# Mixtures handled two batches at a time: a schedule change on one core

**Trace summary.** One profiled execution on the slowest core, in us unless ns is written; L12 is line 12 of the kernel. 1 busy time (PEld: TensorE's weight loads), 2 busy tenths in 40 slices (PEclk: granted clock), 3 DMA queues, 4 the chain that ended last, 5 costly groups with the idle time before them and its releaser, 6 DMA issues.

```text
span 108.9 us, 1951 instructions
## 1 busy us (share of the span) xinstructions
PE 102.8 (94%) x592; PEld 87.5 (80%) x592; DVE 86.3 (79%) x295; ACT 58.7 (54%) x149; POOL 54.1 (50%) x79
## 2 busy tenths in 40 slices
PE   3996999999999999999999999999999999999970
PEld 3994778788989988867898888887778888888950
DVE  0177699999998799999799996987389986867850
ACT  4063759475354548754599579855363344352520
POOL 3004998899999999920999799600000000000000
PEclk9999999999999999999999999999999999999996
DMA  2956999638847433011000000000000111011022
GB/s 75 291 173 155 276 369 328 192 95 196 278 143 225 156 121 100 0 44 53 6 3 0 0 0 0 0 0 0 0 0 8 46 48 48 0 51 26 23 75 75
DMA packets 10956, 10.02 MB, mean 92 GB/s; under 512 B 1306, under 2 KB 10946, under 8 KB 10946
## 3 DMA queue, kind: packets, MB, share of 16 engines
q1 hardware_dynamic: 9570, 8.85, 27.4%
q10 hardware_dynamic: 1376, 1.05, 3.4%
HBM read 8.82 MB, written 1.07 MB: 91 GB/s over the span
## 4 chain that ended last, share of the span: by engine, by line
PE 83%; DMA 12%; SPq 1%; DVE 1%; issue 0%
PE ring L896 13%; PE ring L804 13%; PE ring L898 13%; PE ring L897 13%; PE red L828 10%; PE ring L805 6%; DMA toep_t<-kpad_dram 6%; DMA kpad_dram<-mix_t 4%; DMA dcol<-in_L_xattn_D 2%; PE zbank L943 2%; PE zbank L944 2%; PE zbank L945 2%; PE obank L910 1%; PE ring L927 1%; PE red L853 1%; PE red L840 1%
## 5 line engine op out<-in xcount | busy, mean ns | idle before, releaser
L1182 DVE SCALAR_TENSOR_TENSOR mix_t<-ring,ctxT_t,mix_t 128x256 f32<-128x256 f32 x52 | 24.8, 483 | 5.3 <-ACT ring L638 3.7
L638 ACT ACTIVATE ring<-ring 128x512 f32<-128x512 f32 (+1 forms) x32 | 18.1, 567 | 19.7 <-PE ring L898 19.0
L896 PE MATMUL ring<-w_hi_t,zT_hi_t 128*128 128x512 f32 x60 | 24.4, 406 | 0.0
L898 PE MATMUL ring<-w_hi_t,zT_lo_t 128*128 128x512 f32 x60 | 23.5, 392 | 0.0
L897 PE MATMUL ring<-w_lo_t,zT_hi_t 128*128 128x512 f32 x60 | 23.4, 390 | 0.0
L383 POOL TENSOR_TENSOR kv_t<-ctxT_t 128x320 f32<-128x320 f32 x25 | 20.8, 860 | 1.4 <-DVE q_t L1058 0.9
L804 PE MATMUL ring<-kv_t,toep_t 128*128 128x288 f32 x64 | 21.3, 414 | 0.2
L805 PEld LDWEIGHTS ring<-kv_t,toep_t 128*128 128x128 f32 x64 | 12.2, 190 | 3.4
L1079 DVE TENSOR_TENSOR zq_t<-ring,qT_t 128x256 f32<-128x256 f32 x32 | 13.3, 416 | 0.6 <-PE ring L805 0.2
L898 PEld LDWEIGHTS ring<-w_hi_t,zT_lo_t 128*128 128x128 f32 x60 | 11.3, 188 | 2.5
L896 PEld LDWEIGHTS ring<-w_hi_t,zT_hi_t 128*128 128x128 f32 x60 | 11.3, 188 | 2.5 <-DVE mix_t L1182 0.2
(11 more groups left out here) (138 smaller groups left out, 173.9 us busy)
## 6 DMA issues: line engine op xcount, KB each, us to landing
ctx_t<-in_L_ffn_expert_w SPq DMA_DIRECT2D x8, 256.0 KB, 4.8
toep_t<-kpad_dram SPq DMA_DIRECT2D x3, 512.0 KB, 7.3
x_t<-in_x SPq DMA_DIRECT2D x8, 128.0 KB
out<-x_t SPq DMA_DIRECT2D x8, 128.0 KB
wlast_t<-in_L_ffn_expert_w SPq DMA_DIRECT2D x1, 768.0 KB, 6.3
ctx_t<-in_ctx ACTq DMA_DIRECT2D x2, 256.0 KB, 3.0
zq_t<-in_x ACTq DMA_DIRECT2D x2, 256.0 KB, 4.3
ctx_t<-in_ctx SPq DMA_DIRECT2D x2, 256.0 KB, 4.3
```

The lines of the kernel that those rows point to most:

```text
L638: act.activation(y, y, ACT.Gelu_apprx_tanh).then_inc(gelu_ready, 1)
L896: pe.matmul(y, hi, whi, start=(c == 0), stop=False)
L898: last = pe.matmul(y, lo, whi, start=False, stop=(c == C - 1))
L1182: dve.scalar_tensor_tensor(out=acc, in0=block_bank(n)[:, L * e:L * (e + 1)], scalar=gate, in1=acc, op0=ALU.mult, op1=ALU.add).then_inc(mix ...
```

**Timings so far.**

| what | us |
|---|---|
| time, median of 3 runs (110.53 to 110.79) | 110.54 |
| time of the profiled execution | 110.7 |
| span of the profiled execution | 108.9 |
| TensorE (PE) busy, share of the span | 102.8 (94%) |
| VectorE (DVE) busy | 86.3 (79%) |
| ScalarE (ACT) busy | 58.7 (54%) |
| GpSimd (POOL) busy | 54.1 (50%) |
| chain of waits that ended last: share of PE | 83% |
| PE busy from 72 to 100 us | 28.00 |

**Reference program.**

```python
logits = einsum('bsh,he->bse', x, router_w) + router_b
top_k_probs, top_k_indices = top_k(softmax(logits), 2)      # renormalised to sum 1, spread to gates
expert_out = gelu(einsum('bsh,ehd->ebsd', x, expert_w) + expert_b)
combined = einsum('bse,ebsd->bsd', gates, expert_out)       # the "mixture"
return einsum('bsd,df->bsf', combined, out_w) + out_b
```

**Change tried.** Seven of the eight mixtures are handled in groups: batches 0 and 1, 2 and 3, 4 and 5, and 6 alone. Each group has one set of transposes, one split on ScalarE and one on VectorE (128 x 512 in place of 128 x 256), one set of projections into both halves of `zbank` and one final addition. The positions in the programs of the engines move accordingly: the first group is turned behind the second routing and projected behind block 19, the second is turned behind block 21 and projected behind block 23, the third behind blocks 24 and 26, and the seventh mixture is turned behind block 28 and projected behind block 31. The number of transposes and matmuls is unchanged. The eighth mixture keeps its own path.

```diff
 FOLDS = ((4, 0), (5, 1), (6, 2), (7, 3), (2, 0), (3, 1), (1, 0))
 WARM_UP = (12, 1, 24, 1, 1)
 EARLY = 2
+MIXES = ((0, 2), (2, 2), (4, 2), (6, 1))
...
                     y = block_bank(n + e)[:, 0:L * m]
                     act.activation(y, y, ACT.Gelu_apprx_tanh).then_inc(gelu_ready, 1)
-            def mixed(b):
-
-                act.wait_ge(mixture_transposed, b + 1)
-
-                if b >= 2:
-                    act.wait_ge(projected, b - 1)
-                act.activation(mixT_hi[:, b % 2], obank[:, 0:C * P], ACT.Copy).then_inc(mixture_high_ready, 1)
+            def mixed(m):
+
+                own = slice(0, L * MIXES[m][1])
+                act.wait_ge(mixture_transposed, m + 1)
+
+                if m:
+                    act.wait_ge(projected, m)
+                act.activation(mixT_hi_t[:, own], obank[:, own], ACT.Copy).then_inc(mixture_high_ready, 1)
             for c in range(C):
                 evacuate(ctxT, red, context_transposed, 0, c, context_evacuated)
...
             z_high(5)
             activate(13)
             activate(14)
-            mixed(0)
             z_high(6)
             z_high(7)
             activate(15)
             activate(16)
-            mixed(1)
             route(1)
             activate(17)
             route_gates(1)
+            mixed(0)
             activate(18)
             activate(19)
+            activate(20)
+            activate(21)
+            mixed(1)
+            activate(22)
+            activate(23)
+            activate(24)
             mixed(2)
-            for n in range(20, 24):
-                activate(n)
-            mixed(3)
-            for n in range(24, 27):
-                activate(n)
-            mixed(4)
+            activate(25)
+            activate(26)
             activate(27)
             activate(28)
-            mixed(5)
+            mixed(3)
             activate(29)
             activate(30)
-            mixed(6)
             activate(31)
             for c, turned in enumerate((obank, red[1])):
-                act.wait_ge(mixture_transposed, B + c)
+                act.wait_ge(mixture_transposed, len(MIXES) + c + 1)
                 act.activation(last_mixT[:, P * c:P * (c + 1)], turned[:, 0:P], ACT.Copy).then_inc(mixture_high_ready, 1)
         @block.tensor
...
                     last = pe.matmul(y, lo, whi, start=False, stop=(c == C - 1))
                 last.then_inc(experts_ready, 1)
-            def mix_transposed(b):
-
-                pe.wait_ge(mixed_in, added(b, EP - 1))
-
-                if b:
-                    pe.wait_ge(mixture_low_ready, b)
+            def mix_transposed(m):
+
+                first, count = MIXES[m]
+                pe.wait_ge(mixed_in, added(first + count - 1, EP - 1))
+
+                if m:
+                    pe.wait_ge(mixture_low_ready, m)
                 else:
                     pe.wait_ge(act_queries_evacuated, 2 * (LOADS - 1))
-                for c in range(C):
-                    last = pe.transpose(obank[:, P * c:P * (c + 1)], mix[:, b % BG, P * c:P * (c + 1)], ident[:, :])
+                for i in range(C * count):
+                    b, c = first + i // C, i % C
+                    last = pe.transpose(obank[:, P * i:P * (i + 1)], mix[:, b % BG, P * c:P * (c + 1)], ident[:, :])
                 last.then_inc(mixture_transposed, 1)
             def last_mixture():
                 own = mix[:, (B - 1) % BG, :]
-                pe.wait_ge(mixture_low_ready, B - 1)
+                pe.wait_ge(mixture_low_ready, len(MIXES))
                 pe.wait_ge(mixed_in, 2 * len(BLOCKS))
                 pe.transpose(obank[:, 0:P], own[:, 0:P], ident[:, :]).then_inc(mixture_transposed, 1)
                 pe.wait_ge(mixed_in, 2 * len(BLOCKS) + 1)
...
                 pe.matmul(red[1][:, 0:P], last_term, ident[:, :], is_transpose=True, start=False,
                           stop=True).then_inc(mixture_transposed, 1)
                 for c in range(C):
-                    pe.wait_ge(mixture_high_ready, B + c)
+                    pe.wait_ge(mixture_high_ready, len(MIXES) + c + 1)
                     for h, y in enumerate(last_banks):
                         last = pe.matmul(y[:, 0:P], last_mixT[:, P * c:P * (c + 1)], ow[:, c, P * h:P * (h + 1)],
                                          start=(c == 0), stop=(c == 1))
                         if c:
                             last.then_inc(projected, 1)
-            def project(b):
-
-                if b == 0:
+            def project(m):
+
+                if m == 0:
                     pe.wait_ge(out_weights_low_ready, 1)
                     pe.wait_ge(gates_ready, 2)
-                if b:
-                    pe.wait_ge(y_ready, b)
-                pe.wait_ge(mixture_low_ready, b + 1)
-                for c in range(C):
-                    hi, lo = mixT_hi[:, b % 2, P * c:P * (c + 1)], mixT_lo[:, b % 2, P * c:P * (c + 1)]
-                    pe.matmul(zbank[:, 0:L], hi, ow_hi[:, c, :], start=(c == 0), stop=False)
-                    pe.matmul(zbank[:, 0:L], hi, ow_lo[:, c, :], start=False, stop=False)
-                    last = pe.matmul(zbank[:, 0:L], lo, ow_hi[:, c, :], start=False, stop=(c == C - 1))
+                if m:
+                    pe.wait_ge(y_ready, m)
+                pe.wait_ge(mixture_low_ready, m + 1)
+                for i in range(MIXES[m][1]):
+                    y = zbank[:, L * i:L * (i + 1)]
+                    for c in range(C):
+                        hi, lo = mixT_hi[:, i, c], mixT_lo[:, i, c]
+                        pe.matmul(y, hi, ow_hi[:, c, :], start=(c == 0), stop=False)
+                        pe.matmul(y, hi, ow_lo[:, c, :], start=False, stop=False)
+                        last = pe.matmul(y, lo, ow_hi[:, c, :], start=False, stop=(c == C - 1))
                 last.then_inc(projected, 1)
             warm_up(WARM_UP[0], ring[RING - 1])
...
             z_transposed(5)
             experts(13, *BLOCKS[13])
             experts(14, *BLOCKS[14])
-            mix_transposed(0)
             z_transposed(6)
             z_transposed(7)
             experts(15, *BLOCKS[15])
             experts(16, *BLOCKS[16])
-            mix_transposed(1)
             route_logits(1)
             experts(17, *BLOCKS[17])
             route_rows(1)
+            mix_transposed(0)
             experts(18, *BLOCKS[18])
             experts(19, *BLOCKS[19])
-            mix_transposed(2)
             project(0)
             experts(20, *BLOCKS[20])
             experts(21, *BLOCKS[21])
-            project(1)
+            mix_transposed(1)
             experts(22, *BLOCKS[22])
             experts(23, *BLOCKS[23])
-            mix_transposed(3)
+            project(1)
+            experts(24, *BLOCKS[24])
+            mix_transposed(2)
+            experts(25, *BLOCKS[25])
+            experts(26, *BLOCKS[26])
             project(2)
-            for n in range(24, 27):
-                experts(n, *BLOCKS[n])
-            project(3)
-            mix_transposed(4)
             experts(27, *BLOCKS[27])
             experts(28, *BLOCKS[28])
-            mix_transposed(5)
-            project(4)
+            mix_transposed(3)
             experts(29, *BLOCKS[29])
             experts(30, *BLOCKS[30])
-            project(5)
-            mix_transposed(6)
             experts(31, *BLOCKS[31])
-            project(6)
+            project(3)
             last_mixture()
         @block.vector
...
                 dve.tensor_tensor(ow_lo_t[:, :], ow_t[:, :], ow_hi_t[:, :].bitcast(F32),
                                   ALU.subtract).then_inc(out_weights_low_ready, 1)
-            def mix_low(b):
-
-                dve.wait_ge(mixture_high_ready, b + 1)
-                dve.tensor_tensor(mixT_lo[:, b % 2], obank[:, 0:C * P], mixT_hi[:, b % 2].bitcast(F32),
+            def mix_low(m):
+
+                own = slice(0, L * MIXES[m][1])
+                dve.wait_ge(mixture_high_ready, m + 1)
+                dve.tensor_tensor(mixT_lo_t[:, own], obank[:, own], mixT_hi_t[:, own].bitcast(F32),
                                   ALU.subtract).then_inc(mixture_low_ready, 1)
             def choose_values(g):
...
                     dve.wait_ge(gates_ready, b // BG + 1)
                 if k == 0 and b >= BG:
-                    dve.wait_ge(mixture_transposed, b - BG + 1)
+                    dve.wait_ge(mixture_transposed, (b - BG) // 2 + 1)
                 acc = mix[:, b % BG, :]
                 first, second = [gates[:, b, 2 * k + e:2 * k + e + 1] for e in range(2)]
                 if n == len(BLOCKS) - 1:
...
                         dve.scalar_tensor_tensor(out=acc, in0=block_bank(n)[:, L * e:L * (e + 1)], scalar=gate,
                                                  in1=acc, op0=ALU.mult, op1=ALU.add).then_inc(mixed_in, 1)
-            def finish(b):
-
-                dve.wait_ge(projected, b + 1)
-                dve.wait_ge(bias_added, b + 1)
```

(52 more changed lines are left out.)

**Effect.** New time over old: 1.018, so slower.

| kernel | median us | range, runs | ratio to before, 95% interval |
|---|---|---|---|
| before | 110.53 | 110.48 to 110.79, 4 | |
| after | 112.36 | 112.16 to 112.68, 4 | 1.018 (1.0144 to 1.0216) |

The change makes the kernel 1.8 us slower by the medians, 2.0 by the ratio, where 1.45 were forecast. The profiled execution of after took 112.16 us, with a span of 110.4.

What follows compares the result with a forecast made beforehand. TensorE, hardly resting from 72 to 100 us, was taken as the bound through waits in its own order; 1.5 + 0.45 - 0.15 - 0.25 - 0.1 = 1.45 us, 110.54 to 112.0 us, range 111.3 to 112.5.

Steps and rivals of the forecast that it cites:

- the turns: On TensorE, three fewer turns from transposes back to matmuls, whose first matmul takes 0.36 against 0.28: gain about 0.25 us.
- the tail: At the end, VectorE is freed of a split and an addition just ahead of block 31's: gain under 0.1 us.
- The wait at the first group's projection: TensorE reaches the projection at about 80.85, but VectorE's split behind block 16 releases it at about 82.35: 1.5 us lost.
- The way named as strongest to the other side: VectorE, relieved of two splits, reaches block 16 far earlier, the first wait vanishes, ending at 110.1 us; chance of faster 0.06.
- The wait at the seventh mixture: Transposes behind block 28 wait from 96.72 until about 97.2 for VectorE's addition of block 27: 0.45 us lost.
- The gain from the wait that TensorE had ahead of block 20: The present wait between six projection matmuls from 80.71 and block 20 at 81.67 goes: gain about 0.15 us.

**Why the prediction was right in its direction and short in its size.**

The forecast was 112.0 us, slower by 1.45, with 112.5 as the upper end of its range; measured were 112.36 us and 1.018 (1.0144 to 1.0216) times the time before, about 2 us by the ratio, which is 112.5. Two of its terms failed, the turns and the tail, both to the same side.

**The main cause of the measured outcome** is the place of one instruction: VectorE's split of the first group's low part stands behind block 16's additions, which hang on the second routing, and TensorE, at its place in the order, waits for it from 79.76 to 81.16, 1.40 us. With that one instruction moved ahead of block 16, and nothing else, the kernel took 111.49 us instead of 112.36, and the stretch from the second routing to the last projection was 1.02 us shorter. That is about half of the loss; the next largest parts are a wait of 0.65 us for the last mixture and one of 0.51 at the seventh.

**The wait at the first group's projection, which hangs on a split behind block 16's additions, forecast 1.5.** Right; it was 1.40. The way to it was right too: VectorE came to block 16 at the same distance from the routing transposes as before (80.61 - 77.36 = 3.25 before, 79.41 - 76.16 = 3.25 after), though it had been freed of two splits ahead of it. It only idled longer, 2.39 us instead of 1.53 ahead of the routing's first reduction. The way named as strongest to the other side, an earlier block 16, did not come about.

**The wait at the seventh mixture, turned behind block 28 before VectorE has added block 27, forecast 0.45.** Right; it was 0.51. With the turn one block later on all three engines the kernel took 112.09 us, the wait was gone, and the stretch 0.57 us shorter; with this and the first group's split ahead of block 16 together the kernel took 110.96 us, 1.0037 (0.9999 to 1.0075) times the time before.

**The gain from the wait that TensorE had ahead of block 20, forecast 0.15.** Right; it was 0.16, and it is gone.

**The gain of 0.25 from three fewer turns between transposes and matmuls did not exist.** This step failed. The prediction took the longer first matmul behind transposes (0.36 instead of 0.28) as a price for every change of kind, to be paid four times instead of seven. Measured from the start of the first transpose to the start of the second matmul behind, less that matmul's usual distance of 0.23, two transposes cost 0.22 us before (93.72 to 94.17) and four cost 0.45 after (85.41 to 86.09). First the rows of before, from the timeline of TensorE:

```profile
93.72 0.38 PE L910 MATMUL obank<-ident,mix_t 128*128 128x128 f32 x2
93.86 0.48 PE L896 MATMUL ring<-w_hi_t,zT_hi_t 128*128 128x512 f32 x1
94.17 0.40 PE L897 MATMUL ring<-w_lo_t,zT_hi_t 128*128 128x512 f32 x1
```

And those of after, from the same view:

```profile
85.41 0.60 PE L915 MATMUL obank<-ident,mix_t 128*128 128x128 f32 x4
85.77 0.47 PE L899 MATMUL ring<-w_hi_t,zT_hi_t 128*128 128x512 f32 x1
86.09 0.39 PE L900 MATMUL ring<-w_lo_t,zT_hi_t 128*128 128x512 f32 x1
```

Four transposes hold the engine 0.36 us until the next matmul starts, two only 0.14; the matmul behind takes 0.31 or 0.32 to its successor in both cases, where 0.23 is usual. Taken singly, the four start at 85.41, 85.53, 85.64 and 85.75, about 0.11 apart, and the matmul behind them at 85.77, only 0.03 after the last; so the 0.08 that this matmul then takes longer is the rest of the last transpose's 0.11, and no price of the turn. A group of two batches pays for both what each paid alone, 0.11 for every transpose, and over all seven mixtures the turns came out equal (seven at 0.22 before, 1.54 in all; 0.39, 0.45, 0.43 and 0.28 after, 1.55 in all, where the first stands behind the routing's transposes and is counted as what it adds there).

**The tail, forecast as a gain under 0.1, was a loss of 0.48.** This step failed too, and it is the larger miss. The prediction counted what VectorE no longer has to do just ahead of block 31, named the wait ahead of the last projection as gone without a price (it was 0.17), and named the gelu and additions of block 31 as what the end hangs on, at no price either. It gave none to the TensorE work that had stood between blocks 30 and 31. What the end hangs on is block 30's gelu and additions, with block 31's behind them, as the chain of waits of after shows (start us, us, what):

```profile
102.31 0.24 PE ring L901
102.57 0.59 ACT ring L640
103.19 0.49 DVE mix_t L1185
103.71 0.49 DVE mix_t L1185
...
104.30 0.36 DVE mix_t L1170
104.68 0.36 DVE mix_t L1173
...
105.18 0.30 PE obank L923
```

Before, a projection and a turn stood between the two blocks. From the timelines of TensorE and VectorE of before:

```profile
100.17 0.39 PE L898 MATMUL ring<-w_hi_t,zT_lo_t 128*128 128x512 f32 x1
100.40 0.28 PE L943 MATMUL zbank<-ow_hi_t,mixT_hi_t 128*128 128x256 f32 x1
...
101.25 0.36 PE L885 MATMUL ring<-w_hi_t,zT_hi_t 128*128 128x256 f32 x1
...
103.75 0.28 PE L918 MATMUL obank<-ident,mix_t 128*128 128x128 f32 x1
...
101.21 1.00 DVE L1182 SCALAR_TENSOR_TENSOR mix_t<-ring,ctxT_t,mix_t 128x256 f32<-128x256 f32 x2 [0.36 <-ACT ring L638]
```

They held TensorE from 100.40 to 101.25, while ScalarE made block 30's gelu (100.60 to 101.18), and VectorE added block 30 (101.21 to 102.21) while TensorE was still at block 31. After, block 31 follows block 30 at once (102.37), its first half is ready at 103.65 while VectorE still adds block 30 (103.19 to 104.19), and block 31's additions start at 104.30. TensorE stands idle from 104.53 to 105.18, 0.65 us, against a wait of 0.17 ahead of the seventh projection before. With five of the six matmuls behind block 31 left out the kernel took 112.62 us, no less, and the wait grew by the 0.6 us that they would have taken: so TensorE does not bound the end, and work placed there is free. The reverse, a turn or a projection put back between blocks 30 and 31, was not tried; that it would cover the wait is read from the traces alone.

Together: 1.40 + 0.51 + 0.65 - 0.16 - 0.17 + 0.01 = 2.24 us by the trace from block 13 on, where 1.45 were forecast. The missing 0.8 is the 0.25 that the turns did not give and the 0.6 between a gain of 0.1 and a loss of 0.48, plus under 0.1 for the second wait, less 0.1 by which the first wait was put too high. The two profiled executions differ by less, 1.46 us (110.7 and 112.16), since this one of after was 0.76 us quicker ahead of block 13 over the same work, half of it by a wait for a transfer that only the one trace of before has; the medians differ by 1.83. Whether after's beginning is quicker as a rule was not tried. So it is in part luck that the time came within 0.4 us of the forecast: the stretch that the change touches was missed by 0.8.

**What to carry to other kernels.**

Where every engine keeps its program order, putting several items into one operation also puts their places together: ask for each new place what its last input hangs on, and read from the rows how far the engine that waits will have come by then. Here one split set two instructions too late made about half of the loss (0.87 of 1.83 us by the medians). Wider operations saved 0.7 us of VectorE's busy time, yet with the two avoidable waits cut down the grouped kernel was no faster than the one before (110.96 us, 1.0037 times, 0.9999 to 1.0075). And TensorE work taken out from between the last blocks laid bare, by the traces, the gelu and additions that it had covered (a wait of 0.65 us for 0.17).

**What the runs showed of the hardware.**

Runs of transposes on TensorE did not become cheaper per piece from two to four: two amid other matmuls cost 0.22 us in all, four cost 0.43 to 0.45. Each lasts 0.27 us in the trace in either case (270 to 272 ns for the 14 of before). The Trainium skill, "TensorE: Matmul & The Clock Gate", section "Part 4: PE-mode transpose", gives about 275 ns for one of 128x128 in a kernel's context (bf16, where these are f32), which agrees with the duration; that, however, is not what one costs TensorE here, 0.11 us, since they overlap with each other and with the matmuls around them. On VectorE the 128x512 split out of PSUM lasts 0.68 us against 0.42 for 128x256, but the next instruction starts 0.60 us behind it (80.33 to 80.93) against 0.33 (82.97 to 83.30), so two in one save 0.06 of VectorE's pace and not the 0.16 that the durations suggest.
